# GCN layer over a 96 x 96 grid: W + I and a 256-pixel addition moved to GpSimd, a bank seeded by ScalarE, a new VectorE order, two sets of store semaphores, and matmuls in the head

### What does this kernel compute?

```python
x = x + conv(group_norm(x, G=32))          # x: (32, 128, 96, 96) float32

def conv(x, w_fc1, w_fc2, gcn_w, gcn_b):
    y = sigmoid(relu(x.mean((2, 3)) @ w_fc1.T) @ w_fc2.T)   # a gate for each channel
    xf = (x * y[:, :, None, None]).reshape(b, c, h * w).transpose(0, 2, 1)
    xw = xf @ gcn_w                                         # 128 x 128
    # each pixel sums itself, its upper and its left neighbour, normed by degree
    agg = segment_sum(xw[:, src, :] * norm[None, :, None], dst)
    return (agg + gcn_b).transpose(0, 2, 1).reshape(b, c, h, w)
```

### What does the change do?

- GpSimd makes `w_plus_eye` = W + I from `w_scaled` for images 1 to 30 (VectorE did it from the scale); VectorE makes the first.
- GpSimd adds x to the last 256 pixels of s of the third third. The second bank of chunk 8 is now seeded: ScalarE writes x of all its 512 pixels into PSUM, TensorE adds W s, and then W x on the first 256 pixels alone, in the place of (W + I) x on 512.
- The store of third j of image t waits for image t - 2; semaphores go by parity of the image.
- VectorE sums the last row of one image and the first row of the next in one instruction; ScalarE sums no row.
- VectorE's order: `add_left(t + 1, 1)` at the end of the loop, `add_up(t + 1, 0)` in the loop of t; in the last image the addition of x is cut in two halves.
- ScalarE's order: `take_bias(t)` ahead of `take(t - 1, 8)`, `store(t, 0)` ahead of `seed(t, 6)`.
- TensorE: statistics, hidden and gate matmuls one bank to three earlier; matmuls whose result is not used while the first image loads.

```diff
+    X_IN_S = BANK // 2
...
-                if t:
-                    act.wait_ge(out_stored[j], 16 * t)
+                if t >= 2:
+                    wait_stored(act, t - 2, j)
                 at = j * TPIX
-                act.dma_start(out_dram[t, :, at:at + TPIX], x_third(t, 0, at, TPIX)).then_inc(out_stored[j], 16)
+                act.dma_start(out_dram[t, :, at:at + TPIX], x_third(t, 0, at, TPIX)).then_inc(out_stored[t % 2][j], 16)
...
+            def seed_last_bank(t):
+                q = CHUNKS - 1
+                wait_taken(act, *place_before(t, q))
+                nc.scalar.activation(ps_chunk(q)[:, BANK:], x_chunk(t, q)[:, BANK:], ACT.Identity).then_inc(bank_seeded, 1)
...
+            for t in range(LAST):
+                later = t + 2 < IMAGES
+                take_bias(t)
                 if t:
                     take(t - 1, 8)
-                take_bias(t)
...
+                take(t, 3)
+                square(t + 1, 4)
+                store(t, 0)
+                seed(t, 6)
+                square(t + 1, 5)
...
+                exp_gate(t + 1)
+                seed_last_bank(t)
+                if later:
+                    square(t + 2, 0)
+                scale_weights(t + 1)
+                store(t, 1)
...
+            def add_eye(t):
+                pool.wait_ge(w_ready, t + 1)
+                if t >= 2:
+                    pool.wait_ge(chunk_mixed, (t - 1) * CHUNKS)
+                nc.gpsimd.tensor_tensor(w_plus_eye[t % 2][:, :], w_scaled[t % 2][:, :], eye,
+                                        ALU.add).then_inc(w_plus_eye_ready, 1)
+
+            def add_x(t):
+                pool.wait_ge(s_ready[2], S_STEPS[2] * (t + 1))
+                s = s_third(t, 2, TPIX - X_IN_S, X_IN_S)
+                nc.gpsimd.tensor_tensor(s, s, x_third(t, 2, TPIX - X_IN_S, X_IN_S), ALU.add).then_inc(x_in_s, 1)
...
+            def sum_rows(t):
+
+                if t % SLOTS == SLOTS - 1 or t == LAST:
+                    sum_last_row(t)
+                    if t < LAST:
+                        sum_first_row(t + 1)
+                else:
+                    wait_x(dve, t, 2)
+                    wait_x(dve, t + 1, 0)
...
             for t in range(LAST):
-                add_left(t, 1, 0, TROWS)
+                add_up(t + 1, 1)
                 take(t, 1)
-                add_up(t + 1, 1)
+                add_up(t + 1, 0)
                 add_up_and_left(t + 1)
-                sum_last_row(t + 1)
+                sum_rows(t + 1)
+                start_top(t + 1)
                 take(t, 4)
-                start_top(t + 1)
                 take_var(t + 1)
                 middle_top(t + 1)
                 take_dev(t + 1)
                 refine_rstd(t + 1)
                 end_top(t + 1)
+                scale_gate(t + 1)
                 take(t, 7)
-                scale_gate(t + 1)
-                if t + 2 < IMAGES:
-                    add_up(t + 2, 0)
-            add_left(LAST, 1, 0, TROWS)
+                add_left(t + 1, 1, 0, TROWS)
+            add_x_in_last(0)
             take(LAST, 1)
-            add_x_in_last()
-            for q in range(2, CHUNKS - 1):
+            take(LAST, 2)
+            add_x_in_last(1)
...
+                    seeded_bank = how == MIXED and (q, b) == (CHUNKS - 1, BANKS - 1)
+                    if seeded_bank:
+                        pe.wait_ge(bank_seeded, t + 1)
+                        pe.wait_ge(x_in_s, t + 1)
...
+                    if seeded_bank:
+                        last = nc.tensor.matmul(bank[:, 0:BANK - X_IN_S], w_scaled[t % 2][:, :],
+                                                x_third(t, j, pixel, BANK - X_IN_S), start=False, stop=True,
+                                                skip_group_check=True)
...
+            def stay_busy(j, at, count):
+
+                for n in range(count):
+                    nc.tensor.matmul(ps_chunk(2)[:, 0:BANK], mean_mix[:, :], x_third(0, j, at + n * BANK, BANK),
+                                     start=True, stop=True)
...
-                    after[6, 0, 1] = lambda: mix_stats(t + 1)
-                    after[7, 1, 1] = lambda: mix_hidden(t + 1)
-                    after[8, 0, 0] = lambda: mix_gate(t + 1)
+                    after[5, 1, 1] = lambda: mix_stats(t + 1)
+                    after[7, 0, 1] = lambda: mix_hidden(t + 1)
+                    after[7, 1, 1] = lambda: mix_gate(t + 1)
```

More of the change, by code:

```diff
@@ L116, in gated_grid_gcn @@
         row_15 = sb("row_15", [CH, W])
-        row_junk = sb("row_junk", [CH, W])
         ps = ctx.enter_context(nc.psum_tensor("ps", [CH, KINDS * CPIX], fp32))
@@ L128, in gated_grid_gcn @@
         x_in = [[sem(f"x_in{n}_{j}") for j in range(THIRDS)] for n in range(SLOTS)]
-        out_stored = [sem(f"out_stored{j}") for j in range(THIRDS)]
+        out_stored = [[sem(f"out_stored{n}_{j}") for j in range(THIRDS)] for n in range(2)]
         eps_set = sem("eps_set")
         rows_summed = sem("rows_summed")
-        first_rows_summed = sem("first_rows_summed")
         first_summed = sem("first_summed")
@@ L163, in gated_grid_gcn @@
         S_STEPS = (3, 1, 2)
+        x_in_s = sem("x_in_s")
         seeded = sem("seeded")
+        bank_seeded = sem("bank_seeded")
         chunk_mixed = sem("chunk_mixed")
@@ L189, in wait_x, with wait_stored @@
             engine.wait_ge(x_in[t % SLOTS][j], 16 * (t // SLOTS + 1))
+        def wait_stored(engine, t, j):
+            engine.wait_ge(out_stored[t % 2][j], 16 * (t // 2 + 1))
         def s_third(t, j, first, n):
@@ L235, in load @@
                 if t >= SLOTS:
-                    sp.wait_ge(out_stored[j], 16 * (t - SLOTS + 1))
+                    wait_stored(sp, t - SLOTS, j)
                 sp.dma_start(x_third(t, j, 0, TPIX),
@@ L277, in square @@
                                      accum_out=stat(t, SQUARES + h)).then_inc(squares_done, 1)
[L279 to L284, removed]
             def take_moments(t):
@@ L349, in store_last @@
                 if q == 6:
-                    act.wait_ge(out_stored[2], 16 * LAST)
-                act.dma_start(out_dram[LAST, :, q * CPIX:(q + 1) * CPIX], x_chunk(LAST, q)).then_inc(out_stored[2], 16)
+                    wait_stored(act, LAST - 2, 2)
+                act.dma_start(out_dram[LAST, :, q * CPIX:(q + 1) * CPIX],
+                              x_chunk(LAST, q)).then_inc(out_stored[LAST % 2][2], 16)
             act.dma_start(mean_mix[:, :], mean_mix_dram).then_inc(mean_mix_in, 16)
@@ L367, in _ @@
             square(1, 1)
-            for t in range(IMAGES):
-                soon, later = t + 1 < IMAGES, t + 2 < IMAGES
+            for t in range(LAST):
+                later = t + 2 < IMAGES
+                take_bias(t)
                 if t:
                     take(t - 1, 8)
-                take_bias(t)
-                if soon:
-                    square(t + 1, 2)
+                square(t + 1, 2)
                 if t:
@@ L378, in _ @@
                 seed(t, 3)
[L379 to L411, removed]
@@ L412, in _ @@
-            act.wait_ge(out_stored[0], 16 * IMAGES)
-            act.wait_ge(out_stored[1], 16 * IMAGES)
-            act.wait_ge(out_stored[2], 16 * (LAST + 2))
+                square(t + 1, 3)
+                take(t, 2)
+                take(t, 3)
[3 more added lines that the diff above has]
+                square(t + 1, 5)
+                take(t, 5)
+                take_moments(t + 1)
+                guess_rstd(t + 1)
+                if later:
+                    take_shift(t + 2)
@@ new lines, in _ @@
+                take(t, 6)
+                take_hidden(t + 1)
+                seed(t + 1, 0)
+                exp_gate(t + 1)
+                seed_last_bank(t)
+                if later:
+                    square(t + 2, 0)
+                scale_weights(t + 1)
+                store(t, 1)
+                if later:
+                    square(t + 2, 1)
+            take_bias(LAST)
+            take(LAST - 1, 8)
+            store(LAST - 1, 2)
+            take(LAST, 0)
+            seed(LAST, 3)
@@ L415, in _ @@
+            take(LAST, 3)
+            seed(LAST, 6)
+            store(LAST, 0)
+            store(LAST, 1)
+            take(LAST, 6)
+            store_last(6)
+            store_last(7)
+            for j in range(THIRDS):
+                wait_stored(act, LAST - 1, j)
+            wait_stored(act, LAST, 0)
+            wait_stored(act, LAST, 1)
+            wait_stored(act, LAST + 2, 2)
             act.wait_ge(last_banks_stored, 16 * BANKS)
@@ L495, in _ @@
                     fix_middle(t)
+                    if t < LAST:
+                        add_x(t)
                 if t + 1 < IMAGES:
@@ L501, in _ @@
                     fix_bottom_right(t + 1)
+                    if t == 0:
+                        pool.wait_ge(params_in, 16)
+                    if 0 < t + 1 < LAST:
+                        add_eye(t + 1)
         @block.vector
@@ L516, in sum_last_row @@
```

(72 more changed lines are left out.)

### Where does the old version spend its time?

How to read it: one execution, slowest core, us unless ns; L and a number is a source line. 1 busy time by engine, 2 the same in 40 slices (tenths; PEclk the granted TensorE clock), 3 DMA queues, 4 the chain that set the end, 5 groups by cost and what they waited for, 6 DMA issues and landing times.

```text
span 729.6 us, 8005 instructions
## 1 busy us (share of the span) xinstructions
PE 700.8 (96%) x1788; PEld 317.8 (44%) x1788; DVE 699.4 (96%) x780; ACT 661.4 (91%) x1082; POOL 358.6 (49%) x549
## 2 busy tenths in 40 slices
PE   2899999999999999999999999999999999999996
PEld 1444444444444444444444444444444444444442
DVE  6999999999999999999999999999999999999995
ACT  6799999999999999999999999999999999999971
POOL 2635655445655444655444655444654436554350
PEclk9999999999999999999999999999999999999999
DMA  9999999999999999999999999999999999999747
GB/s 371 425 416 428 429 428 430 430 429 430 427 429 430 427 429 427 430 430 430 428 428 430 428 429 426 428 429 423 428 425 426 424 427 426 418 427 425 331 208 313
DMA packets 28990, 302.84 MB, mean 415 GB/s; under 512 B 3216, under 2 KB 3472, under 8 KB 4880
## 3 DMA queue, kind: packets, MB, share of 16 engines
q1 hardware_dynamic: 14832, 151.79, 49.4%
q10 hardware_dynamic: 14112, 150.54, 48.6%
HBM read 151.32 MB, written 150.99 MB: 414 GB/s over the span
## 4 chain that ended last, share of the span: by engine, by line
PE 61%; DMA 31%; issue 3%; ACT 2%; DVE 1%; ACTq 0%; DVEq 0%; SPq 0%
PE ps L743 45%; DMA out<-x_slots 30%; PE ps L748 14%; PE ps_mean L705 1%; ACT junk L276 1%; DMA x_slots<-in_x 1%; ACT x_slots L336 1%; PE ps_gate L724 0%; DVE x_slots L575 0%; DVE s_ring L542 0%; PE ps_gate L712 0%; PE ps_gate L717 0%; ACT ps L331 0%; DVE s_ring L554 0%; ACTq L344 0%
## 5 line engine op out<-in xcount | busy, mean ns | idle before, releaser
L743 PE MATMUL ps<-s_ring,w_scaled 128*128 128x512 f32 x1152 | 545.5, 602 | 3.7 <-ACT ps L331 1.7
L743 PEld LDWEIGHTS ps<-s_ring,w_scaled 128*128 128x128 f32 x1152 | 211.5, 191 | 237.3 <-issue 236.0
L276 ACT ACTIVATE junk<-x_slots,shift 128x1536 bf16<-128x1536 f32 x192 | 300.5, 1565 | 5.0 <-DMA x_slots<-in_x 1.3
L336 ACT ACTIVATE x_slots<-ps,bias 128x1024 f32<-128x1024 f32 x189 | 207.1, 1101 | 22.8 <-PE ps L743 8.0
L554 DVE TENSOR_TENSOR s_ring<-s_ring,x_slots 128x1140 f32<-128x1140 f32 (+3 forms) x128 | 218.9, 1711 | 0.0
L527 DVE SCALAR_TENSOR_TENSOR s_ring<-x_slots 128x2976 f32<-128x2976 f32 (+1 forms) x62 | 204.6, 3300 | 0.5 <-POOL s_ring L474 0.5
L748 PE MATMUL ps<-x_slots,w_plus_eye 128*128 128x512 f32 x372 | 192.5, 599 | 0.0
L575 DVE SCALAR_TENSOR_TENSOR x_slots<-ps,bias,x_slots 128x1024 f32<-128x1024 f32 x98 | 125.0, 1276 | 5.9 <-PE ps L743 5.9
L479 POOL TENSOR_TENSOR s_ring<-s_ring,edge 128x64 f32<-128x64 f32 x32 | 10.3, 323 | 224.0 <-DVE s_ring L554 224.0
L425 POOL TENSOR_TENSOR stats<-x_slots 128x1 f32<-128x1 f32 x32 | 104.9, 3278 | 10.2 <-DMA x_slots<-in_x 10.2
L445 POOL TENSOR_SCALAR half_col<-x_slots 128x96 f32<-128x96 f32 x32 | 105.1, 3286 | 0.0
(11 more groups left out here) (57 smaller groups left out, 341.5 us busy)
## 6 DMA issues: line engine op xcount, KB each, us to landing
out<-x_slots ACTq DMA_DIRECT2D x95, 1536.0 KB, 19.1
x_slots<-in_x SPq DMA_DIRECT2D x93, 1536.0 KB, 12.4
x_slots<-in_x SPq DMA_DIRECT2D x5, 768.0 KB, 8.0
out<-x_slots ACTq DMA_DIRECT2D x2, 512.0 KB, 3.7
x_slots<-in_x SPq DMA_DIRECT2D x1, 576.0 KB, 3.8
out<-x_slots SPq DMA_DIRECT2D x2, 256.0 KB, 3.5
params<-in_params SPq DMA_DIRECT2D x1, 256.5 KB, 11.0
x_slots<-in_x SPq DMA_DIRECT2D x1, 192.0 KB, 2.8
```

What stands on the lines that cost most here:

```text
L276: nc.scalar.activation(junk[:, :], x_third(t, 0, h * HPIX, HPIX), ACT.Square, bias=of(shift, t), accum_out=stat(t, SQUARES + h)).then_inc( ...
L336: nc.scalar.activation(x_chunk(t, q), ps_chunk(q), ACT.Identity, bias=of(bias, t)).then_inc(act_took, 1)
L743: last = nc.tensor.matmul(bank, w_scaled[t % 2][:, :], s_third(t, j, pixel, BANK), start=how != SEEDED, stop=how != MIXED, skip_group_chec ...
```

### What were the times without the change?

| what | value |
|---|---|
| median of 3 runs | 731.58 us (731.09 to 731.71) |
| the profiled execution, its own time | 731.59 us |
| its span | 729.6 us |
| PE busy | 700.8 us (96%) |
| DVE busy | 699.4 us (96%) |
| ACT busy | 661.4 us (91%) |
| POOL busy | 358.6 us (49%) |
| DMA | 302.84 MB, 415 GB/s over the span |
| chain that ended last | PE 61%, DMA 31%, issue 3%, ACT 2% |

### What was predicted before the run?

The prediction took TensorE (21.76 us per image, up to about 433 us), then steps along stores with the DMA full, as bounds; 731.6 - 10.5 (earlier image 31) - 1.5 (halved addition) = 719.6, said as 720 us, range 714 to 728.

### Faster or slower?

Change in run time: +0.24%.

The changed kernel takes 732.99 us (median of 16 runs, 732.01 to 735.65). The kernel before, run beside it, takes 731.65 us (731.09 to 732.34). The ratio is 1.0024, with a 95% interval of 1.0017 to 1.0031: slower by a quarter of a per cent, where 720 us was forecast.

The account below looks back on a forecast made before the run.

Parts of the forecast that it names:

- TensorE's period becomes about 21.3 us: On TensorE, per image: 256 of 512 columns of one x matmul go, 0.43 us less than the 21.76 us before.
- VectorE loses W + I and follows: On VectorE, 118.7 us busy in 120: without W + I (0.35 us) it keeps up with TensorE's shorter period.
- the way to a slower kernel: GpSimd's additions held up behind VectorE's 3.3 us instructions, or the new order, push the period to 22.4 us: 741 us; slower 0.06.
- the store wait: ScalarE's wait for the previous image's store makes steps of 22.2 us from 433 us; waiting two images back frees it.
- 10.5 us won until image 31: Start of the last image on TensorE: about 696 us, where it was 706.8 us before.
- The limit by loads at 696 us: Last load lands at 679 us, 5 us into image 30; image 31 starts 16.5 us later, not at an unheld 684.
- The warm head wins nothing, as the DMA is full: At the kernel's start: the warm head gains no time, because the DMA is already full.
- that speed is worth nothing while the DMA is full: Faster TensorE and VectorE, under 22.0 us per image, pay only after the last load, where the DMA stood at 0.65.
- the 22.0 us that I had put on the bytes: DMA time per image: 9.44 MB at 429 GB/s take 22.0 us.
- The halved addition: In the last image: the addition of x in two halves saves some 1.5 us of the stall.

### Why was the prediction wrong?

It said that TensorE and then the DMA bound the kernel before, that 0.43 us less matmul work per image would bring the image from 21.76 to 21.3 us, that the last image would start at 696 us held by loads only, and that the time would be 720 us. It is 732.99 us, against 731.65 us before: 0.24% slower, with an interval of 0.17% to 0.31%.

Two steps failed, each for about half of the 13.0 us between forecast and result. W + I on GpSimd cost 6.0 us (733.0 against 727.0 us without it; 7.3 us by the ratios), and the period of an ordinary image, 21.84 us, the rest. The main cause of the measured outcome, that the kernel is slower than before and not 0.8% faster, is W + I on GpSimd.

**The first step that failed: "TensorE's period becomes about 21.3 us".** TensorE's saving was worth almost nothing, because VectorE's work and the path through ScalarE were already as long as TensorE's own work. An image of the kernel before took 21.76 us with TensorE busy throughout, and I read that as TensorE's period, with VectorE (118.7 us busy in 120) to be relieved by W + I. With nothing but the store semaphores and the matmul saving in the kernel before, no work added anywhere, the image takes 21.69 us, so 0.07 us of 0.43 us count, and the time goes from 726.8 to 724.8 us. The chain leaves TensorE there for hidden matmul, seed, gate, a square of 1.56 us, scaled weights and bias matmul, and VectorE, not relieved in that run, idles 1.6 us in 200.

In the changed kernel the image takes 21.84 us, and TensorE waits 0.42 us in each for ScalarE's last squares before the statistics matmul. Taking a further 0.43 us per image of matmul work away leaves it at 21.84 us. With the statistics matmul put back where it was the image takes 21.75 us: TensorE waits for the pooled means, and VectorE idles only 0.11 us per image. With work left out of both ScalarE and VectorE, about 0.8 us per image each, it is 21.76 us, although VectorE now idles 6.9 us in 200; TensorE waits for the pooled means. With ScalarE's order shortened on top of that it is still 21.75 to 21.85 us. So there isn't one other limit but several within 0.1 us of each other, and no run removed them all; what the last one is stays open. An engine that is busy 119.55 of 120 us hides everything that is only a little shorter than its work.

**The second step that failed, and the one that turned a gain into a loss: "VectorE loses W + I and follows".** It did not, and neither did GpSimd's half idle time make the two additions free. VectorE's busy time went from 699.4 to 703.5 us. One reason is that its first addition of an image takes 3.61 us where it took 3.35 us, behind GpSimd's W + I, which eats most of what VectorE gave away; without that W + I it takes 3.35 us again. GpSimd's busy time went from 358.6 to 623.1 us, since several of its instructions last as long as the VectorE instruction beside them. In two of 32 images its last edge addition came 0.1 us too late behind a VectorE instruction; W + I then came 3.4 us later, TensorE waited 2.4 us, and these images took 26.16 and 24.45 us, 6.9 us together. In the first of them TensorE came back at half of its speed, with passes of 0.86 us in place of 0.43. With W + I not made at all after the first image, the kernel takes 727.0 us, ratio 0.9924 against 1.0024, and has no such image. I named this mechanism as the way to a slower kernel, but as a stretch of every image to 22.4 us; it came as rare long images, of which the sum was as little foreseen as their number. W + I put back on VectorE is no cure by itself: 732.4 us, as every image then takes 21.99 us.

The Trainium skill states, on the page "SBUF — State Buffer" in the section "Who interferes with whom", that a VectorE instruction with two SBUF inputs contends with a GpSimd instruction that reads SBUF, and that the port pair they share is an exclusive lock, which whoever issues first has for the whole instruction. By that rule the 0.3 us addition that lasts 3.38 us behind a 3.32 us VectorE addition is what is to be expected, and the trace agrees.

**What was right: the store wait.** The kernel before had waited in ScalarE for the store of the image before: the chain's first store step is at 443 us, and from 464 us on its images took 21.9 to 22.8 us. With the two sets of store semaphores alone the kernel takes 726.8 us, ratio 0.9932 (0.9918 to 0.9947), every image but the first and the last 21.7 to 22.0 us. So 5.0 us are from this part, and in the changed kernel the long images (6.9 us) and the ordinary image's 0.09 us in 27 images (2.4 us) eat them, with 1.5 us won in the first image on the other side.

**The term "10.5 us won until image 31"** was made from both steps (706.8 - 696 is 10.8). TensorE began that image at 709.4 us, 2.6 us later than before. The limit by loads at 696 us was never reached: the earliest start in any run was 698.6 us, with work left out of ScalarE and VectorE. In that run the first third of image 31 had landed 2.0 us before VectorE read it, so I estimate from this margin that loads would hold the image at about 696.6 us. This part of the forecast looks right.

**"The warm head wins nothing, as the DMA is full"** was wrong by its reason. The first image took 20.95 us and not 22.48 us, 1.5 us less: its first four passes took 1.95 us where they had taken 3.75 us, and as loads did not hold the kernel this counts. It isn't sure to come: with the same matmuls in the head, but the statistics matmul put back, the first image took 22.28 us. And "that speed is worth nothing while the DMA is full" fell too: the kernel before with the store semaphores alone runs at 21.76 us per image to its end, under the 22.0 us that I had put on the bytes, because it lives on the loads that are ahead. **The halved addition** did take the last image's stall away. That stall was 0.78 us, and the forecast had 1.5 for it. The compute from the last bias to the issue of the last store shrank from 17.8 to 16.5 us, and the last stores took 4.6 us to land where they had taken 3.5 us, so 0.2 us of it were left in the span.

The range of 714 to 728 us and a chance of 0.06 for slower rested on one number, TensorE's busy share. The chain of waits could not warn, as it follows only the loop that is the longest; VectorE's 118.7 us busy in 120 could.

### What carries over to other kernels?

Before work is taken from the engine that looks full, the other loops through the same iteration have to be measured: add up the work of the next busiest engine, follow every short dependent path (statistics, gate, weights) from engine to engine, and if one of them is within some tenths of a microsecond of the period, a saving on the full engine is worth only the difference. An addition on a half idle GpSimd is not cheap beside a VectorE without gaps: each of its instructions can last as long as VectorE's, and if a result is needed within a few microseconds, the price comes as rare long iterations, which only a list of all iterations' lengths shows. When a change bundles several parts, the cheap one may carry the gain: two semaphore sets alone gave 0.7%.

### What did the runs show of the hardware?

- GpSimd and VectorE: a GpSimd addition of 128x32 took 0.30 us when it came ahead of a VectorE addition, and 3.38 us when it came 0.11 us behind one; W + I on GpSimd, 128x128, took 2.80 us in the mean, and 0.35 us on VectorE. The price went both ways: VectorE's addition behind W + I took 3.61 us, and 3.35 us without it. Four GpSimd instructions of each ordinary image of the changed kernel last 2.7 to 3.5 us:

```profile
L450 POOL TENSOR_TENSOR top<-row 128x95 f32<-128x95 f32 x13 | 45.1, 3472 | 0.0
L487 POOL TENSOR_TENSOR s_ring<-s_ring,edge 128x64 f32<-128x64 f32 x13 | 44.7, 3438 | 0.0
L448 POOL TENSOR_SCALAR top<-x_slots 128x1 f32<-128x1 f32 x13 | 41.8, 3218 | 0.0
L504 POOL TENSOR_TENSOR w_plus_eye<-w_scaled,params 128x128 f32<-128x128 f32 x13 | 35.6, 2742 | 11.4 <-ACT w_scaled L316 11.4
```

- TensorE's clock after a long wait: it waited 2.37 us for W + I at 74.65 us, and the granted clock of the next stretch is 0.64 in the mean, with passes of 0.86 us where they take 0.43 us, the lower of the two levels (1.2 against 2.4 GHz). After a wait of the same length at 428.50 us it stayed at the full clock. Busy time by stretch of the kernel after:

```profile
72.00:76.00 4.00, 1.63 (x4) 0.82 (x4) 4.00 (x4) 3.91 (x5) 3.91 (x4) 0.94 1.01 430
76.00:80.00 4.00, 4.00 (x7) 1.53 (x6) 2.60 (x2) 0.27 (x2) 3.92 (x6) 0.64 1.01 430
```

- The DMA carried 420 to 429 GB/s in the stretches of all kernels from 80 to 680 us, with a busy share of 1.00 to 1.01, and yet behind the head no load was waited for, even at 21.69 us per image (9.44 MB in 21.69 us are 435 GB/s). The four image slots, loaded ahead, covered the difference: an image's loads land every 22.3 us, and where an image took 21.76 us the first third was 15.2 us early for image 6 and 2.0 us early for image 31. A full DMA doesn't bound a kernel while such a lead lasts, but the lead shrinks by the difference in every image.
